# A new written-out order per engine for the main loop and the expert stage of a four-layer model on eight cores

## The chip, the cores and the metric

One Trainium2 chip, all 8 NeuronCores, one launch. The metric is the device time of the slowest core in microseconds. Each core runs the same program on its own data order, and nothing is exchanged between cores. All arithmetic is float32, but for the 0/1 marks of the ranking (bfloat16).

## The reference, cut to what matters

`x` is 32 sequences of 32 tokens with 128 features (1024 tokens), `cond_1024` one vector per sequence. Four layers follow each other:

```python
# layer 0: attention with 16 heads of 64, then 8 experts that each pick their 128 best tokens of all 1024
shift = silu(t) @ W_ada.T + b_ada
h = ln(x) * ln1_g + ln1_b + shift
q, k, v = split_heads(h @ Wqkv.T)                    # 16 heads of 64
q, k = ln(q) * qn_g + qn_b, ln(k) * kn_g + kn_b      # a norm per head
x = x + merge(softmax(q @ k.T / 8) @ v) @ Wout.T
gate = softmax(tok @ Wgate.T); vals, idx = top_k(gate.T, 128)
y = gelu(ln(tok[idx]) @ fc1s.T + b1s) @ fc2s.T + b2s; tok[idx] += y * vals
# layers 1 and 2: four stages  x = x + gate_k * ff_k(ln(x) * (1 + scale_k) + shift_k)
# layer 3: graph attention of each sequence over its first 20 tokens, twice, then relu and add
```

The ranking needs the gate of all 1024 tokens, so every core computes queries, keys and attention weights of all of them, but the rest only for its own 128.

## The kernel before, in words

The tokens are 8 groups of 128 (4 sequences); group 0 is the core's own one. A token's features lie on the 128 partitions when they are the input of a product (`hT`), and tokens lie on the partitions otherwise. The program is written per engine as plain instruction lists: each engine (TensorE `pe`, VectorE `dve`, ScalarE `act`, GpSimd `pool`, SyncE `sp`) runs its own list in order, and waits on semaphores where data comes from another engine or a buffer must be free. There is no scheduler; the order in each list is the schedule, and a wait holds all that stands behind it on that engine.

**Main loop.** Steps i = 0 to 8, on group g = i for the projection, g1 = i - 1 for the head norms' end and the scores, and g2 = i - 2 for softmax and gate.
- TensorE: `transpose_h` (line 1014) turns a normalised group around; `queries_keys` (1026) makes 512 of the 2048 query and key columns per call, four banks; `heads_T` (1039) transposes the scaled heads, 512 columns per call into two banks in turn (`tb(0)`, `tb(1)`); `scores` (1049) is 64 small products; `folded_values` (1062), `weights_T` (1073) and `logits` (1088, 1090) give the gate logits of a group without its attention output, as the output and gate weights are folded together (`w_u`).
- ScalarE: `square` (459) of each 512 columns, `head_log` and `head_power` (465, 471) that turn 8 heads' sums of squares into 1/std, `affine` (479, 487) that copies transposed heads to `qT` and `kT`, `exponent` (493), `copy_aT` (498), and the copies of own work.
- VectorE: `square_sum` (684), `scale_heads` (692), `affine_second` (707), `maximum` (714), `less_max` (721), `denominator` and its reciprocal (725, 728), `copy_u4` (698), `normalize` (659), `modulate` (666), `gate_logits` and `gate_probs` (737 to 761).
- GpSimd: `divide` (357), small constants, gates and biases of the later layers.

**Own work** (only for group 0: folding of weights, values, attention output, output product, gates of later layers, probabilities turned around) uses the same two banks as `heads_T`. TensorE gives it two slots in a step, `own_first(i)` before and `own_second(i)` after `scores`; ScalarE copies it out at the end of its step, before the last 8 heads' logarithm.

**Ranking.** `compare(g)` (765) marks for every own token, expert and token of group g whether the other probability is larger; `count` (1212) adds the marks by products with a ones column. Ties with an earlier own token are handled by `same` and `same_before` (868, 423). A token is picked when its count is below 128; `wgt` (911) is the probability then, else 0.

**Expert stage.** `expert_first(e)` (1223) and `expert_second(e)` (1239) are two layers of expert e for all own tokens; `hidden` (509) is the gelu between them. VectorE adds biases (`with_bias`, 874) and then `weigh` (880, 883) adds the weighted outputs. The counts stand before experts 3 and 5. The exponentials of the gate and the gelu need different tables of ScalarE, loaded by lines 541, 593, 596, 601, 603.

**Tail.** Four stages (1348 to 1373, VectorE 936 to 949), each a chain through all engines, with filler products (`stay_busy`, 1019) on TensorE while it waits; then the graph layer.

## Time and profile before

| | us |
|---|---|
| median of 3 runs (154.76 to 155.66) | 155.53 |
| the profiled execution's own time | 155.57 |
| its span on the slowest core (core 5; the cores have 150.2 to 153.8) | 153.8 |
| busy: TensorE / VectorE / ScalarE / GpSimd | 136.8 / 117.4 / 110.7 / 32.8 |
| TensorE's first product of step 0 / step 2 / step 7 | 13.97 / 30.62 / 84.42 |
| stage 0 of the tail starts on VectorE | 122.41 |

The span is from the first to the last instruction of one execution on its slowest core; the run's own time is 1.8 us longer. Products are pipelined on TensorE, so a busy TensorE is not one at its peak. The share of busy time is a mean over stages with different limits; each stage has to be read by itself.

### The profile page before, as it was taken

Reading aid. Unit: us, or ns where it says so; the run is one execution under the profiler, and the core shown is the slowest. Engines: PE = TensorE matmul, PEld = TensorE weight load, DVE = VectorE, ACT = ScalarE, POOL = GpSimd, SP = SyncE. Lnnn points to the kernel's source line nnn. Section 1 sums busy time; section 2 is a strip of 40 time slices with the busy share of each in tenths; the row PEclk is TensorE's granted clock in tenths of the full one; section 3 lists DMA queues with packets and bytes.
Section 4 is the critical chain, followed back from the end, with each engine's and each line's share of the span. In section 5 each row is a group of like instructions: output and inputs, shape, how many; then the busy total and the mean of one; then the engine's idle time right before and its main releaser. Section 6 shows DMA issues by size and latency. Waiting matters only on the chain.

```text
span 153.8 us, 4907 instructions; the slowest of 8 cores (150.2 to 153.8 us)
## 1 busy us (share of the span) xinstructions
PE 136.8 (89%) x1956; PEld 98.4 (64%) x1956; DVE 117.4 (76%) x265; ACT 110.7 (72%) x248; POOL 32.8 (21%) x59
## 2 busy tenths in 40 slices
PE   7699699999999999887899978886999999989982
PEld 5376285875655657446468556775999776666741
DVE  0364998996998998999999998899986823434493
ACT  3101599798799889599799795798899487776270
POOL 1202890302017042049250021115000101110000
PEclk9999999999999999999999999999999999999999
DMA  5699989900170610802700000000000000000000
GB/s 98 156 364 382 321 253 314 227 25 4 15 261 5 228 45 4 258 19 27 257 0 4 4 0 4 0 4 0 4 4 2 2 4 0 0 0 0 4 0 21
DMA packets 3919, 12.77 MB, mean 83 GB/s; under 512 B 692, under 2 KB 1208, under 8 KB 3640
## 3 DMA queue, kind: packets, MB, share of 16 engines
q1 hardware_dynamic: 3896, 12.45, 27.0%
q8 instruction: 16, 0.26, 0.7%
q14 instruction: 7, 0.06, 0.1%
HBM read 12.38 MB, written 0.07 MB: 81 GB/s over the span
## 4 chain that ended last, share of the span: by engine, by line
PE 45%; DVE 23%; issue 14%; ACT 12%; DMA 3%; POOL 1%; SPq 0%; ACTq 0%; DVEq 0%; POOLq 0%
PE PS_ALL L1026 7%; PE PS_ALL L1019 6%; PE PS_ALL L1239 4%; DVE ss L684 4%; PE PS_ALL L1252 4%; ACT sq L459 3%; PE PS_ALL L1039 3%; DVE qkn L692 3%; DVE cmp L765 3%; DMA x<-in_x 3%; ACT kT L487 3%; DVE smx L721 3%; PE PS_ALL L1223 2%; DVE mx L714 2%; PE PS_ALL L1373 2%
## 5 line engine op out<-in xcount | busy, mean ns | idle before, releaser
L1026 PE MATMUL PS_ALL<-wqk,hT 128*128 128x512 f32 x64 | 31.9, 599 | 1.5 <-DVE wqk L678 1.5
L684 DVE TENSOR_REDUCE ss<-sq 128x8 f32<-128x512 f32 x32 | 21.3, 680 | 4.0 <-ACT sq L459 3.7
L692 DVE TENSOR_TENSOR qkn<-PS_ALL,rstd 128x512 f32<-128x512 f32 x32 | 21.9, 686 | 2.3 <-ACT rstd L471 2.0
L459 ACT ACTIVATE sq<-PS_ALL 128x512 f32<-128x512 f32 x32 | 18.2, 591 | 4.6 <-PE PS_ALL L1026 4.3
L1039 PE MATMUL PS_ALL<-early,qkn 128*128 128x128 f32 x128 | 18.6, 277 | 1.4 <-DVE qkn L692 0.7
L1039 PEld LDWEIGHTS PS_ALL<-early,qkn 128*128 128x128 f32 x128 | 14.6, 143 | 7.7 <-issue 4.0
L487 ACT ACTIVATE kT<-PS_ALL,early 64x512 f32<-64x512 f32 x24 | 18.3, 766 | 0.1
L357 POOL TENSOR_TENSOR smx<-smx,rden 128x512 f32<-128x512 f32 x6 | 6.3, 1047 | 42.3 <-DVE rden L728 42.3
L1026 PEld LDWEIGHTS PS_ALL<-wqk,hT 128*128 128x128 f32 x64 | 10.3, 191 | 5.8 <-issue 3.6
L1019 PE MATMUL PS_ALL<-fc,early 128*128 128x256 f32 (+3 forms) x40 | 13.5, 440 | 0.0
L465 ACT ACTIVATE vpe<-ss,eps 128x8 f32<-128x8 f32 x32 | 9.5, 298 | 4.7 <-DVE ss L684 4.3
L479 ACT ACTIVATE qT<-PS_ALL,early 128x512 f32<-128x512 f32 x16 | 11.7, 773 | 1.1 <-PE PS_ALL L1039 1.0
L765 DVE TENSOR_TENSOR cmp<-wout_nat,padj 128x1024 bf16<-128x1024 f32 x8 | 10.5, 1320 | 0.1
L1049 PE MATMUL PS_ALL<-kT,qT 128*32 128x64 f32 x512 | 9.1, 221 | 0.4 <-ACT kT L487 0.4
L1049 PEld LDWEIGHTS PS_ALL<-kT,qT 128*32 128x32 f32 x512 | 7.7, 110 | 2.1 <-issue 1.1
L509 ACT ACTIVATE hid<-PS_ALL,early 128x128 f32<-128x128 f32 x32 | 8.9, 380 | 0.1
L1223 PE MATMUL PS_ALL<-gT,fc 128*128 128x128 f32 x64 | 8.7, 281 | 0.3 <-issue 0.3
L493 ACT ACTIVATE smx<-smx 128x512 f32<-128x512 f32 x8 | 5.1, 632 | 5.2 <-DVE smx L721 5.2
L1239 PE MATMUL PS_ALL<-fc,hid 128*128 128x128 f32 x64 | 8.7, 282 | 0.1
L1223 PEld LDWEIGHTS PS_ALL<-gT,fc 128*128 128x128 f32 x64 | 7.7, 191 | 0.7 <-issue 0.5
L1019 PEld LDWEIGHTS PS_ALL<-fc,early 128*128 128x128 f32 x40 | 6.4, 193 | 2.5 <-issue 1.9
L431 POOL TENSOR_TENSOR fxg<-x,gbias 128x128 f32<-128x128 f32 x4 | 1.8, 453 | 28.9 <-DVE x L928 16.2
(212 smaller groups left out, 270.4 us busy)
## 6 DMA issues: line engine op xcount, KB each, us to landing
fc<-in_fc SPq DMA_DIRECT2D x8, 512.0 KB, 5.5
mid_sb<-in_mid SPq DMA_DIRECT2D x1, 1666.0 KB, 16.1
rows_sb<-in_rows SPq DMA_DIRECT2D x1, 1286.0 KB, 20.1
wqk<-in_wqk SPq DMA_DIRECT2D x4, 256.0 KB, 7.7
mid_sb<-in_mid SPq DMA_DIRECT2D x1, 512.0 KB, 8.7
wout_nat<-in_wout_nat SPq DMA_DIRECT2D x1, 512.0 KB, 7.7
wv_nat<-in_wv_nat SPq DMA_DIRECT2D x1, 512.0 KB, 8.6
wv<-in_wv SPq DMA_DIRECT2D x1, 512.0 KB, 9.7
```

What stands on the lines that cost most here:

```text
L459: AC(sq[:, c % 2, :], qk_bank(c), ACT.Square).then_inc(sq_done, 1)
L479: AC(qT[:, rs, :], heads_bank(g, r).rearrange("p (r t) -> p r t", r=4), ACT.Identity, scale=col("qn_g"), bias=col("qn_b")).then_inc(t_copi ...
L487: last = AC(kT[hs, rs, :, par, :], heads_bank(g, r)[hs, :].rearrange("p (r b t) -> p r b t", r=4, t=N), ACT.Identity, scale=col("kn_g")[hs ...
L684: V.tensor_reduce(ss[:, 8 * c:8 * (c + 1)], sq[:, c % 2, :].rearrange("p (h d) -> p h d", d=HD), AX.X, ALU.add).then_inc(ss_done, 1)
L692: V.tensor_tensor(heads(qkn[:, cs]), heads(qk_bank(c)), over(rstd[:, 8 * c:8 * (c + 1)], 8, HD), ALU.mult).then_inc(qkn_done, 1)
L765: V.tensor_tensor(cmp[:, g, :, :], own_p[:, :, :], over(padj[:, g, :], E, P), ALU.is_lt).then_inc(cmp_done, 1)
L1019: M(out[:, 0:width], ident, fc1[:, 0, 0:width], start=True, stop=True, skip_group_check=True)
L1026: M(qk_bank(c), hT[:, P * g:P * (g + 1)], wqk[:, CH * c:CH * (c + 1)], start=True, stop=True).then_inc(qk_mm, 1)
L1039: last = TR(heads_bank(g, r)[:, P * j:P * (j + 1)], qkn[:, CH * r + P * j:CH * r + P * (j + 1)], ident)
L1049: last = M(S0[bs, :].rearrange("p (u r m) -> p u r m", u=2, m=N)[:, :, r, :], qT[:, r, bs], kT[:, r, b, :, :], start=True, stop=True)
L1223: last = M(bank(e % NQ)[:, P * c:P * (c + 1)], fc1[:, e, P * c:P * (c + 1)], gT[:, :], start=True, stop=True)
L1239: last = M(out_bank(e)[:, 0:D], hid[:, e % NHID, c, :], fc2[:, e, c, :], start=(c == 0 and e < E - 1), stop=(c == DC - 1))
```

## The change

**Head norms 16 at a time.** `head_log` and `head_power` take 16 heads, twice per group, and the power for heads 16 to 31 of group g1 is the first ScalarE instruction of the next step. **Tokens normalised up front.** GpSimd normalises groups 1 to 7 in place in its setup, and `transpose_h` comes two steps ahead. **Own work in fixed slots.** One bank, `tb(i % 2)`, holds both halves of a step's own work; `own_first(i)` stands between `queries_keys(g, 2)` and `logits`, and waits until the third affine copy has left that bank; `own_second(i)` is the end of the step on TensorE and on ScalarE. The own work itself comes a step earlier from step 4 on. `logits` run three groups behind. **Ranking.** The gate batches are (0), (1 to 3), (4 to 6), (7); ties go through `ordered`, a probability with a tie term made on GpSimd, in place of `same`; the counts are spread over the expert stage, group 7's last, just ahead of expert 7's second layer. **Expert stage.** New order; biases of experts 0 to 3 and 4, 5 are added in one pass each. ScalarE loads three tables in place of five. **Tail.** The shares of stages 1 to 3 are made within stages 0 to 2 (in place of a filler product) and copied by VectorE, which also takes the adjacency sums there; the mask offsets go to stages 2 and 3.

The diff, cut to its core (removed lines are mostly left out, as the code before stands above):

```diff
...
@@ -74,11 +74,11 @@
 NADA = MID["gate0"][0]
 CHUNKS = [2, 2, 1, 2]
 HIDDEN = [D * c for c in CHUNKS]
-BATCHES = [(0, 3), (3, 6), (6, 7), (7, G)]
+BATCHES = [(0, 1), (1, 4), (4, 7), (7, G)]
+BATCH_OF = [n for n, (a, b) in enumerate(BATCHES) for _ in range(a, b)]
 AHEAD = 3
...
+    def normalize(g):
+        pool.wait_ge(rstd1_done, 1 + sum(g >= last for _, last in STATS))
+        PS(x[:, g, :], x[:, g, :], mv1[:, g, 0:1], rstd1[:, g:g + 1], ALU.subtract, ALU.mult).then_inc(xn_later, 1)
...
         pool.wait_ge(wscale_done, (c + 1) // 2)
         PT(w, w, wmean[:, 8 * c:8 * (c + 1)].unsqueeze(2).to_broadcast([P, 8, HD]), ALU.subtract).then_inc(wc_done[c % 2], 1)
     nc.gpsimd.memset(kT[:, :, :, :, :], 0.0).then_inc(own_zero, 1)
     token_rstd(1)
+    normalize(2)
+    token_rstd(2)
+    for g in range(AHEAD, G):
+        normalize(g)
     nc.gpsimd.memset(attnT_own[:, :, :], 0.0).then_inc(own_zero, 1)
     nc.gpsimd.memset(gw[:, :, :, :], 0.0).then_inc(gzero, 1)
     nc.gpsimd.memset(kv[:, :, :, :, :, :], 0.0).then_inc(gzero, 1)
...
     for i in range(2, G + 1):
...
+        if i == 2:
+            pool.wait_ge(wu_done, 1)
             for k in range(4):
                 PS(shift[:, k, :], ada_raw[:, k, 0, :], col(f"shift{k}"), 0.0, ALU.add, ALU.add).then_inc(shift_done, 1)
...
+            pool.wait_ge(v_mm, 2)
+            pool.wait_ge(ptie_done, 1)
+            PT(ordered[:, :, :], tri.unsqueeze(1).to_broadcast([P, E, P]), over(ptie[:, :], E, P), ALU.mult).then_inc(ordered_done, 1)
+            pool.wait_ge(ordered_done, 1)
+            PT(ordered[:, :, :], ordered[:, :, :], over(prob[:, 0, :], E, P), ALU.add).then_inc(ordered_done, 1)
         if i == 6:
...
-    def head_log(g, c):
-        hs = slice(8 * c, 8 * (c + 1))
-        act.wait_ge(ss_done, 4 * g + c + 1)
+    def head_log(g, n):
+        hs = slice(16 * n, 16 * (n + 1))
+        act.wait_ge(ss_done, 4 * g + 2 * n + 2)
         AC(vpe[:, hs], ss[:, hs], ACT.Ln, scale=1.0 / HD, bias=eps0[:, 0:1]).then_inc(vpe_done, 1)
-    def head_power(g, c):
-        hs = slice(8 * c, 8 * (c + 1))
-        act.wait_ge(vpe_done, 4 * g + c + 1)
-        need(act, qkn_done, 4 * (g - 1) + c + 1)
+    def head_power(g, n):
+        hs = slice(16 * n, 16 * (n + 1))
+        act.wait_ge(vpe_done, 2 * g + n + 1)
+        need(act, qkn_done, 4 * (g - 1) + 2 * n + 2 if g else 0)
         AC(rstd[:, hs], vpe[:, hs], ACT.Exp, scale=-0.5).then_inc(rstd_done, 1)
...
+    for i in range(G):
         g, g1, g2 = i, i - 1, i - 2
...
+        if g1 >= 0:
+            head_power(g1, 1)
             affine(g1, 0)
...
         if g2 >= 0:
             exponent(g2)
         if g1 >= 0:
+            affine(g1, 1)
+        square(g, 0)
+        if i == 0:
+            scale_mean(3)
+        square(g, 1)
+        if g1 >= 0:
             affine(g1, 2)
...
+            affine(g1, 3)
+        head_log(g, 0)
+        head_power(g, 0)
+        square(g, 2)
+        square(g, 3)
+        own_first(i)
+        if g2 >= 0:
+            copy_aT(g2)
+        head_log(g, 1)
+        if i == 3:
             gate_exp(0)
...
+        if i == 6:
             gate_exp(1)
...
+        own_second(i)
+    head_power(G - 1, 1)
+    affine(G - 1, 0)
+    affine(G - 1, 1)
+    exponent(G - 2)
+    affine(G - 1, 2)
+    affine(G - 1, 3)
+    copy_aT(G - 2)
     exponent(G - 1)
     gate_exp(2)
     load_table(ACT.Gelu_apprx_tanh)
+    hidden(0)
+    hidden(1)
+    copy_aT(G - 1)
     hidden(2)
...
     load_table(ACT.Exp)
     gate_exp(3)
     load_table(ACT.Gelu_apprx_tanh)
...
+    for e in range(3, E):
         hidden(e)
...
     token_stats(range(*STATS[0]))
...
+    for i in range(G):
         g, g1, g2 = i, i - 1, i - 2
...
         if g2 >= 0:
             maximum(g2)
...
+        if g1 >= 0:
+            scale_heads(g1, 1)
+        if g2 >= 0:
+            less_max(g2)
+        if g1 >= 0:
+            scale_heads(g1, 2)
+            scale_heads(g1, 3)
+        if g2 >= 0:
+            denominator(g2)
+        if i + 1 < G:
+            modulate(i + 1)
+        if i == 4:
+            gate_probs(0)
+        if i == 7:
+            gate_probs(1)
             dve.wait_ge(rstd2_done, 1)
             V.tensor_scalar(xnm[:, :], x[:, 0, :], mv2[:, 0:1], rstd2[:, 0:1], ALU.subtract, ALU.mult).then_inc(xnm_done, 1)
...
         if g2 >= 0:
...
+            reciprocal(g2)
         if g1 >= 0:
             affine_second(g1)
...
+        square_sum(g, 0)
+        square_sum(g, 1)
+        if i < 2:
+            dve.wait_ge((d_x0, d_x)[i], 16)
+            token_stats(range(*STATS[i + 1]))
+        if i in (3, 4):
+            own_blocks((2 * i - 6, 2 * i - 5))
         if i == 6:
...
+            own_tokens()
+        if i == 7:
             compare(0)
...
+    b2s = lambda a, b: rows_sb[:, ROW["b2s"][0] + D * a:ROW["b2s"][0] + D * b]
+    def with_bias(a, b, out):
+        dve.wait_ge(fc2_mm, b)
+        V.tensor_tensor(y_sb[:, a:b, :].rearrange("p e d -> p (e d)"), out, b2s(a, b), ALU.add).then_inc(y_done, 1)
     def weigh(n, a, e):
@@ -882,50 +882,55 @@
             to = acc[:, :] if n % 2 else x[:, 0, :]
             V.scalar_tensor_tensor(to, a, wgt[:, e:e + 1], to, ALU.mult, ALU.add).then_inc(comb_done, 1)
+    scale_heads(G - 1, 1)
+    maximum(G - 2)
+    scale_heads(G - 1, 2)
+    less_max(G - 2)
+    scale_heads(G - 1, 3)
+    denominator(G - 2)
+    affine_second(G - 1)
+    reciprocal(G - 2)
+    compare(2)
+    copy_u4(G - 2)
     maximum(G - 1)
     less_max(G - 1)
...
+    dve.wait_ge(u4_mm, G)
     gate_logits(2)
...
+    copy_u4(G - 1)
     denominator(G - 1)
...
+    reciprocal(G - 1)
     dve.wait_ge(rden_done, G)
     V.tensor_tensor(by_head(smx[:, :]), by_head(smx[:, :]), over(rden[:, :], H, N), ALU.mult).then_inc(attn_done, 1)
...
+    compare(3)
     gate_probs(2)
     compare(4)
+    gate_logits(3)
     compare(5)
...
+    gate_probs(3)
...
+            dve.wait_ge(share_mm, k + 2)
+            V.tensor_copy(share[:, k + 1, 0:HIDDEN[k + 1]], LATER_SHARE[:, 0:HIDDEN[k + 1]]).then_inc(share_done, 1)
+        if k == 0:
+            dve.wait_ge(adj_done, 2)
+            V.tensor_reduce(cond[:, :], adjf[:, :].rearrange("p (k l) -> p k l", l=L), AX.X, ALU.add).then_inc(cond_done, 1)
+        if k == 1:
+            V.tensor_reduce(vb[:, :], adjw[:, :].rearrange("p (k l) -> p k l", l=L), AX.X, ALU.add).then_inc(vb_done, 1)
+            dve.wait_ge(cond_done, 1)
+            V.tensor_scalar(amask[:, :], cond[:, :], 0.0, None, ALU.is_gt).then_inc(amask_done, 1)
         dve.wait_ge(f_2, k + 1)
         V.tensor_tensor(ft[:, :], X[:, 0:D], gates[:, k, :], ALU.mult).then_inc(f_resm, 1)
...
         else:
-            need(pe, at_copied, g - 1)
+            own_read(g)
         for j in range(4):
             last = TR(heads_bank(g, r)[:, P * j:P * (j + 1)], qkn[:, CH * r + P * j:CH * r + P * (j + 1)], ident)
         last.then_inc(t_done, 1)
...
+    def own_first(i):
+        if i > 0:
+            pe.wait_ge(t_copied, 4 * i - 1)
+            pe.wait_ge(k_copied, i)
+        if i == 1:
+            for k in range(4):
+                shift_scale(k)
...
+    def count(g):
+        if g == 0:
+            pe.wait_ge(qkn_done, 4 * G)
+        pe.wait_ge(cmp_done, g + 1)
         for e in range(E):
...
+            last = M(COUNT[:, e:e + 1], cmp[:, g, e, :], one_b, start=(g == 0 and e == 0), stop=(g == G - 1), skip_group_check=True)
+        if g == G - 1:
+            last.then_inc(count_mm, 1)
     def expert_first(e):
         if e == 0:
...
+        g, g1, g2, g3 = i, i - 1, i - 2, i - 3
+        if g1 >= 0:
+            heads_T(g1, 0)
+        queries_keys(g, 0)
+        if g1 >= 0:
+            heads_T(g1, 1)
+        queries_keys(g, 1)
+        if g1 >= 0:
+            heads_T(g1, 2)
+            heads_T(g1, 3)
+        queries_keys(g, 2)
+        own_first(i)
+        if g3 >= 0:
+            logits(g3)
         if g2 >= 0:
             folded_values(g2)
+        queries_keys(g, 3)
+        if g1 >= 0:
+            scores(g1)
+        if g2 >= 0:
             weights_T(g2)
...
+        own_second(i)
+        if i + 2 < G:
+            transpose_h(i + 2)
+    heads_T(G - 1, 0)
+    logits(G - 3)
+    heads_T(G - 1, 1)
     folded_values(G - 2)
...
     heads_T(G - 1, 2)
+    expert_first(0)
     heads_T(G - 1, 3)
...
+    scores(G - 1)
+    weights_T(G - 2)
+    logits(G - 2)
+    folded_values(G - 1)
     expert_first(1)
...
     expert_first(2)
...
+    count(0)
+    count(1)
+    count(2)
+    weights_T(G - 1)
     expert_second(0)
...
+    logits(G - 1)
+    expert_second(1)
     expert_first(3)
...
+    count(3)
+    expert_second(2)
     expert_first(4)
...
+    expert_second(3)
     expert_first(5)
...
+    count(4)
+    expert_second(4)
+    expert_first(6)
+    count(5)
+    expert_second(5)
+    expert_first(7)
+    count(6)
+    expert_second(6)
+    count(7)
+    expert_second(7)
     def shared_first(k):
...
             M(stage_bank(k, c)[:, 0:P], mid(f"f1w{k}", c), fh[:, :], start=False, stop=True).then_inc(f_1, 1)
-        stay_busy(bank((k + 1) % 2), 1, P)
+        if k < 3:
+            later_share(k + 1)
+        else:
+            stay_busy(bank((k + 1) % 2), 1, P)
         need(pe, f_resm, k)
```

## Rows read from the trace of the kernel before

**Rows 1.** Stretch, length; busy PE, PEld, DVE, ACT, POOL (instructions); clock, DMA share, GB/s

```profile
42.34:51.76 9.42, 9.28 (x172) 5.86 (x170) 8.67 (x17) 8.84 (x22) 3.34 (x9) 1.00 0.39 132
...
84.42:94.89 10.47, 8.71 (x174) 6.09 (x173) 9.95 (x18) 8.20 (x19) 1.05 (x1) 1.00 0.01 3
94.89:108.17 13.28, 10.54 (x230) 9.09 (x230) 12.32 (x27) 10.86 (x21) 3.92 (x4) 1.00 0.00 1
108.17:122.41 14.24, 14.24 (x216) 13.44 (x209) 11.86 (x37) 12.20 (x30) 0.00 (x0) 1.00 0.01 3
```

**Rows 2.** Grouped lines of steps 3 to 7, forms apart (busy us, mean ns, idle before)

```profile
L692 DVE TENSOR_TENSOR qkn<-PS_ALL,rstd 128x512 f32<-128x512 f32 x20 | 13.7, 686 | 1.9 <-ACT rstd L471 1.7
L684 DVE TENSOR_REDUCE ss<-sq 128x8 f32<-128x512 f32 x20 | 13.3, 681 | 0.7 <-ACT sq L459 0.6
L487 ACT ACTIVATE kT<-PS_ALL,early 64x512 f32<-64x512 f32 x15 | 11.5, 765 | 0.1
...
L465 ACT ACTIVATE vpe<-ss,eps 128x8 f32<-128x8 f32 x20 | 5.9, 297 | 2.4 <-DVE ss L684 2.4
...
L471 ACT ACTIVATE rstd<-vpe 128x8 f32<-128x8 f32 x20 | 4.1, 207 | 0.3
L707 DVE TENSOR_SCALAR kT<-PS_ALL,early 64x512 f32<-64x512 f32 x5 | 4.1, 819 | 0.2
...
L765 DVE TENSOR_TENSOR cmp<-wout_nat,padj 128x1024 bf16<-128x1024 f32 x2 | 2.4, 1214 | 0.0
```

**Rows 3.** Timeline, two steps: start us, us, engine, instruction

```profile
29.60 0.69 DVE L684 TENSOR_REDUCE ss<-sq 128x8 f32<-128x512 f32 x1
...
57.99 1.28 DVE L684 TENSOR_REDUCE ss<-sq 128x8 f32<-128x512 f32 x2 [0.19 <-ACT sq L459]
...
67.21 0.21 ACT L503 ACTIVATE gsub<-gsub 128x24 f32<-128x24 f32 x1
```

**Rows 4.** Chain that ended last, in order of time, TensorE: start us, us

```profile
19.43 0.44 PE PS_ALL L1039 x4
...
30.79 0.86 PE PS_ALL L1026 x2
...
36.79 0.39 PE PS_ALL L1062 x32
...
38.92 1.03 PE PS_ALL L1049 x64
...
109.33 0.89 PE PS_ALL L1223 x8
...
118.36 0.38 PE PS_ALL L1212 x16
```

**Rows 5.** Timeline of the expert stage: gate probability, table load, activations

```profile
102.75 0.18 DVE L761 TENSOR_TENSOR padj<-prob,pstep 128x24 f32<-128x24 f32 x1
...
107.89 1.28 ACT L596 ACT_TABLE_LOAD   x1
...
109.19 1.14 ACT L509 ACTIVATE hid<-PS_ALL,early 128x128 f32<-128x128 f32 x4
```

**Rows 6.** Timeline of the weighting on VectorE

```profile
118.78 0.17 DVE L911 SCALAR_TENSOR_TENSOR wgt<-PS_ALL,prob 128x8 f32<-128x8 f32 x1 [0.98 <-PE PS_ALL L1212]
...
120.80 0.35 DVE L883 SCALAR_TENSOR_TENSOR x<-rows_sb,wgt,x 128x128 f32<-128x128 f32 x1
121.06 0.35 DVE L883 SCALAR_TENSOR_TENSOR xnm<-PS_ALL,wgt,xnm 128x128 f32<-128x128 f32 x1
...
122.02 0.35 DVE L928 SCALAR_TENSOR_TENSOR x<-PS_ALL,wgt,x 128x128 f32<-128x128 f32 x1
```

**Rows 7.** Timeline of the tail, stage 0: offset products and the wait for the second layer

```profile
126.28 0.57 PE L1355 MATMUL PS_ALL<-aoff,early 128*128 128x80 f32 x4
126.48 0.29 DVE L946 TENSOR_TENSOR ft<-PS_ALL,gates 128x128 f32<-128x128 f32 x1 [1.78 <-PE PS_ALL L1373]
```

**Rows 8.** Span and mean granted TensorE clock of core 4

```profile
core 4: 153.6 us, clock 0.978
```

557 lines of the change are left out of this document (201 added, 356 removed).

## The prediction

> **Names.** Step g works on token group g. QK c is the product of query/key columns 512c to 512c+511 (line 1026); sq c its square on ScalarE, ss c the head sum (684), sh c the scaling to qkn (692) on VectorE; hT r the four transposes of one 512-column piece (1039); aff2 is VectorE's share of the third affine copy (707). "Own" work is what only the core's own group needs.
>
> **What bounds the kernel now.** I read the stages first. In the loop no engine rests: in step 3 VectorE is busy 8.67 of 9.42 us, ScalarE 8.84, TensorE 9.28, and in step 7 VectorE 9.95 of 10.47 [rows 1]. So a step costs about VectorE's work plus 0.5 to 0.8 us, and a new order can win little there unless it takes work off VectorE. After the loop 27.5 us pass until stage 0 of the tail begins, with VectorE idle 3.4 us and TensorE idle 2.7 us, all of the latter ahead of 108.17 [rows 1].
> The prices come from the grouped lines: a 512-column pass of VectorE has 0.68 us, aff2 0.82, a comparison 1.21, a 512-column kT copy on ScalarE 0.77, a logarithm over 8 heads 0.30 [rows 2]. Durations overlap: two sums in a row take 1.28 us, so each costs 0.60 and hands over after 0.69 [rows 3]. A handover between engines is 0.03 to 0.05 us. On TensorE the chain of waits gives true intervals: QK 0.86, folded values 0.39, four transposes 0.44, scores 1.03, one half of an expert 0.89, 16 counting products 0.38 [rows 4]. Logits are 40 products like the 32 of folded values, 0.5.
>
> **What the change takes off the engines.** The 8-head logarithm and power come four times a step now, 16-head ones twice. No row has 16 heads; the gate's exponential over 24 columns takes 0.21 us [rows 3], no more than the power over 8 [rows 2], and the bound on the other side is a doubling to 0.60. I take 0.30 and 0.21, which frees about 1 us of ScalarE per step. The Trainium skill (ScalarE: Activation LUTs, What ACT_TABLE_LOAD costs) puts an ACTIVATE at a fixed part plus 0.833 ns per column, so 7 ns for eight more columns; the two rows agree with it.
> VectorE loses seven normalisations (128-column passes, 0.27 apart [rows 6], 1.9 us in all) to GpSimd, the 1.2 us equality test and 1.4 us of adjacency sums (these go to the tail), about 6 us with small items, and gets nothing big. But look where: steps 3 to 7 lose four normalisations and the adjacency sums, and get the fourth own transpose, a second gate batch and the expert input's normalisation. Their VectorE work stays at 50.3 us by my count, against 49.4 us busy now. The loop can win only VectorE's idle time, some 3 us over these steps.
>
> **Steps 0 and 1.** ss 3 of step 1 starts at 29.60 and ends at 30.3 now [rows 3]. With the change step 0 is shorter, because centring of columns 1024 to 1535 no longer waits behind the first sum. But step 1 puts 16 shift/scale and 16 gate-fold products (32 at the 0.11 us of a transpose, 3.5 us) ahead of QK 3, and I again come to 30.3. GpSimd's queue holds normalisation 2 behind the kT memset and the root, until 20.0; TensorE waits 2 us for it, and ScalarE's and VectorE's norms of step 0 cover that (sh 1 cannot start before 20.3); without this cover it would cost about 1 us.
>
> **The round of a step.** I follow one step from sh 1 to the next sh 1, as the new order links the engines.
> (a) VectorE: sh 1, less-max, sh 2, sh 3, denominator at 0.60, modulate 0.3, reciprocal 0.2, aff2 0.83: 4.35 us.
> (b) TensorE stands at its own-work slot, which uses the bank that aff2 reads. This is an added wait, in each step; behind it in the queue stand the own work, logits 0.5, folded 0.4, QK 3 0.86, scores 1.1, transposed weights 0.44, the second own half.
> (c) ScalarE has the copy of the second own half (0.5) AHEAD of the power for heads 16 to 31 (0.21), and sh 1 waits for that power: 0.8 us with handovers.
> The last of these ends the round, or VectorE's own sum if that is longer. Sums:
> step 2: 4.35 + (0.95 own + 0.4 + 0.86 + 1.1 + 0.44 + 0.95 + waits 0.15) + 0.8 = 10.0;
> step 3: VectorE 4.35 + two sums 1.2 + two own transposes 1.2 + gate 0.4 + u4 0.25 + sh 0 0.6 + two sums 1.3 = 9.3, then logarithm, gate exponential, two copies, power 1.35: 10.65;
> step 4: 4.35 + gate probabilities 1.0 (five dependent passes like 102.75's [rows 5]) + 1.2 + 1.2 + 0.25 + 0.6 + 1.3 = 9.9, then 1.1: 11.0;
> step 5: 4.35 + 0.95 + 0.5 + 0.4 + 0.86 + 1.1 + 0.44 + 0.95 + 0.8 = 10.4;
> step 6: 4.35 + 16 output products 1.8 + 0.5 + 0.4 + 0.86 + 1.1 + 0.44, then aT copy 0.55, logarithm, gate exponential, power 0.65: 10.65;
> step 7: 5.35 + 1.2 + two comparisons 2.4 + 0.25 + 0.6 + 1.3, then 0.55: 11.65.
> The first sh 1 (of step 2's round) waits for scores 1.1, 16 narrow value-fold products 1.4, their copy and the power after QK 3 of step 1 ends at 29.0: 32.1. The six rounds add 64.35, so sh 1 of the last group starts at 96.45.
>
> **The ending, from that sh 1.** sh 1, maximum, sh 2, less-max 2.5; exponential 0.55; three kT copies 2.35: scores of group 7 start at 5.5 and end at 6.6. TensorE has one expert half to cover this and waits 1.8 us, as the halves of experts 1 and 2 are queued behind the scores. Transposed weights, aT, logits 6, folded values: 8.6. Gate maximum and difference, u4, denominator, reciprocal, product: 10.95. ScalarE: gelu table 1.28 and two experts' activations (1.1 each [rows 5]) stand ahead of aT of group 7, which ends at 13.35; logits 7 at 13.9. Then activation 2, the exp table, one tiny exponential, the gelu table (2.6 us of loads): activation 3 ends at 18.2, where TensorE waits 0.6. From there it has eight expert halves 7.1, four counts 0.9 and the bias 0.24: expert 7 ends at 26.5, and the last count, queued just ahead of it, at 25.4.
> The weighting can begin only after the last count. Now it starts at 118.78 and its result is written at 122.37, 3.6 us for the weights and 11 passes 0.27 apart, with three experts' second halves beside it [rows 6]. It has 10 passes after the change, 3.3 us, with one second half beside it. So x is ready at 28.75, that is at 96.45 + 28.75 = 125.2, against 122.37: +2.8 us. Of this about 2 us is the weighting that lost its cover. Two table loads fewer do not pay for it, as TensorE is late here.
>
> **The tail.** Each of stages 0 to 2 gets a share product (0.25 to 0.45) in place of filler and a copy on VectorE, and stages 0 and 1 the adjacency sums. VectorE has a 1.78 us wait there [rows 7]; product behind the first layer 0.9, copy 0.4 (from nothing, if it fits in the wait, to the 0.68 of a 512-column pass), sum over 440 columns 0.61 at the rate of ss: 1.95, so 0.2 late in stage 0, about even in 1 and 2. The masks' offset products (four, 0.5 [rows 7]) move from stages 0 and 1 to 2 and 3, where each adds to TensorE's filler ahead of the next transpose: 0.4 in stage 2, next to nothing in stage 3. Sum +0.6, from +0.1 to +1.2.
>
> **Sum.** The profiled execution took 155.57 us around its span of 153.8, level with the median of 155.53. 155.6 + 2.8 + 0.6 = **159.0 us**. Leaving out VectorE collisions and refills makes such a sum rather short than long; errors in each round of 0.2 us give plus or minus 1.2.
>
> **Rivals.** I call anything beyond 1% (1.6 us) a difference, about what these runs can tell.
> *The waits hide (0.23).* If aff2 arrives before TensorE reaches the slot, and the second own copy before the square sums end, the rounds fall to VectorE's work (8.3, 9.9, 10.5, 8.3, 9.55, 12.0) plus today's 0.6: 62.15, 2.2 less, and 156.8 us. For it speaks that VectorE hides nearly everything now; against it, that its rounds for own work on TensorE (2, 5, 6) are 0.5 to 1.5 us shorter than the TensorE leg.
> *The ending is TensorE's work alone (0.16).* With that, if the sixteen expert halves (14.2 us), the counts and the last group's own chain fill TensorE from the last sh 1 on, 22 us of work and 2.7 of weighting give 24.7 in place of 28.75: 152.8, **faster**. It decides by activation 3: it must end by about 14.5 us after that sh 1, not 18.2. For it: TensorE has no idle after 108.17 now. Against: table loads and the exponential of the last gate batch stand ahead of it in ScalarE's queue.
> *The clock falls (0.08).* The new ending has TensorE gaps of 1.6 and 1.8 us. Core 4 ran at a mean granted clock of 0.978, which at its lower level (1.2 GHz) in place of 2.4 is some 7 us, with a span of 153.6 [rows 8]; core 5 stayed at 1.000. The same on the slowest core adds up to 2.6 us: 161.6. The Trainium skill (TensorE: Matmul & The Clock Gate, Part 1: The HAM clock gate) says that idleness takes the clock down and activity gives it back; core 4's row shows a lower clock, and no row here shows a gap that caused it.
>
> **How the numbers follow.** Forecast 0.53 (157.2 to 161.0), and the rivals 0.23, 0.16, 0.08. Slower by over 1%: 0.53 and 0.08, less a little: 0.60. Within 1%: 0.24. Faster: 0.16. The range runs from 153.8, which takes in the hidden waits and a partly filled ending, to 162.0, the clock.
>
> **What would show it.** Right: TensorE idle ahead of line 1141's or own-bank products with aff2 as releaser; sh 1 waiting for the power 0.5 to 1.4 us per step; a gap on TensorE before the last scores; wgt less than 2 us before the end of the last expert. Wrong: a step mean under 10.2 us, or VectorE busy over 95% in steps 3 to 7; activation 3 early; 16-head logarithms well over 0.30.

## The result, and the profile after the change

The change makes the kernel slower: 165.28 us median (163.86 to 179.97, 6 runs), against 155.49 (154.69 to 155.66, 6 runs) on the same chip; the ratio is 1.062, with a 95% interval of 1.057 to 1.067. Three runs of the kernel after are left out of the ratio, as the cores of one half of the chip were over 1% longer than the other half at a lower clock: 180.0 and 175.9 us (mean clocks of 0.77 to 0.80 on four and two cores) and 163.9 us. The profiled execution's span is 162.4 us on core 5; it was 153.8. The forecast was 159.0, its range ended at 162.0: the sign was right, the size too small by 6 us, outside the range.

A fixed point in each step finds where the time went: the end of its last square sum on VectorE, ss(step, 3). "x" is the end of the last weighting pass, the one that adds expert 7. On core 5, ss(2, 3) is the end of these rows, first before and then after (the second row holds two sums):

```profile
39.98 0.67 DVE L684 TENSOR_REDUCE ss<-sq 128x8 f32<-128x512 f32 x1
43.66 1.41 DVE L696 TENSOR_REDUCE ss<-sq 128x8 f32<-128x512 f32 x2
```

From each fixed point to the next, all in us:

| | first instruction to ss(0, 3) | to ss(1, 3) | to ss(2, 3) | to ss(7, 3) | to x | to the end | span |
|---|---|---|---|---|---|---|---|
| before, core 5 | 21.5 | 8.8 | 10.4 | 53.4 | 28.3 | 31.4 | 153.8 |
| before, core 7 | 18.3 | 8.8 | 10.4 | 53.4 | 28.3 | 31.4 | 150.7 |
| after, core 5 | 18.3 | 12.4 | 14.4 | 53.2 | 30.8 | 33.3 | 162.4 |
| after, core 7 | 17.9 | 10.7 | 10.0 | 53.0 | 30.8 | 33.2 | 155.7 |

Steps 3 to 7 take what they took, to 0.2 to 0.4 us. Core 5 loses 3.6 us in step 1, 4.0 in step 2, 2.5 in the ending and 1.9 in the tail, and has 3.4 back at the start and in the loop. Core 7 runs the same instructions and loses only 1.5 us in steps 1 and 2 together. The stretches of two microseconds show what differs. Core 5 (busy us of TensorE, its weight loads, VectorE, ScalarE, GpSimd, instructions in brackets; then TensorE's granted clock, DMA share, GB/s):

```profile
16.00:18.00 2.00, 0.13 (x1) 0.00 (x0) 1.79 (x4) 1.30 (x4) 1.72 (x4) 1.00 1.09 334
18.00:20.00 2.00, 1.67 (x6) 1.21 (x7) 1.97 (x4) 1.09 (x3) 0.27 (x1) 0.66 0.98 299
20.00:22.00 2.00, 2.00 (x7) 1.33 (x6) 0.44 (x2) 0.22 (x2) 0.00 (x0) 0.50 0.94 307
26.00:28.00 2.00, 2.00 (x20) 2.00 (x19) 1.97 (x10) 1.00 (x3) 0.98 (x2) 1.00 0.90 352
28.00:30.00 2.00, 2.00 (x36) 1.10 (x39) 0.21 (x2) 0.67 (x3) 1.89 (x3) 0.72 0.68 219
30.00:32.00 2.00, 2.00 (x49) 1.83 (x41) 1.42 (x3) 0.61 (x4) 2.00 (x4) 0.50 0.24 98
38.00:40.00 2.00, 2.00 (x9) 1.19 (x8) 0.30 (x2) 1.55 (x3) 1.52 (x3) 0.72 0.00 0
```

and core 7:

```profile
20.00:22.00 2.00, 2.00 (x12) 1.27 (x11) 0.71 (x2) 1.93 (x4) 0.00 (x0) 1.00 0.97 339
30.00:32.00 2.00, 2.00 (x14) 1.47 (x14) 1.65 (x3) 1.48 (x4) 2.00 (x2) 1.00 0.23 97
```

and core 5 of the kernel before:

```profile
28.00:30.00 2.00, 2.00 (x73) 1.76 (x72) 1.84 (x4) 1.70 (x7) 1.15 (x1) 1.00 0.86 216
```

The clock column tells it: on core 5 TensorE falls to its lower level (0.50, which is 1.2 GHz of 2.4) from about 18.6 to 22 us and from 28.9 to 39. Before the change it was at 1.00 on this core throughout. TensorE's queue on core 5 shows what stood ahead of each fall (start, us, tile, shape, count, idle before):

```profile
18.33 0.33 PE L1030 MATMUL PS_ALL<-early,x 128*128 128x128 f32 x1 [2.20 <-POOL x L364]
...
24.50 1.90 PE L1116 MATMUL PS_ALL<-siluT,mid_sb 128*128 128x4 f32 x16
26.26 1.93 PE L1121 MATMUL PS_ALL<-early,wout_nat 128*128 128x8 f32 x16
28.05 1.24 PE L1042 MATMUL PS_ALL<-wqk,hT 128*128 128x512 f32 x2
29.22 1.94 PE L1066 MATMUL PS_ALL<-kT,qT 128*32 128x64 f32 x64
31.09 3.60 PE L1128 MATMUL PS_ALL<-wg_blk,wv_nat 128*128 128x16 f32 x16
35.62 1.92 PE L1042 MATMUL PS_ALL<-wqk,hT 128*128 128x512 f32 x2
```

Ahead of the first fall TensorE had been idle, waiting for GpSimd's normalisation of tile 2. Ahead of the second it was busy without a gap, but with 16 products of 4 and 8 columns in a row. (The rows count instructions, and each float32 product is two of them, so x16 is 8 products. The counts of products ahead of this section, such as 16 shift/scale, 16 gate folds and 64 scores, are such instructions too; their prices are per instruction and hold.) In the low stretch QK takes 1.92 us instead of 1.02, the folded values 3.60 instead of 1.96. VectorE, the bound of the loop, then waits:

```profile
23.41 0.82 DVE L719 TENSOR_SCALAR kT<-PS_ALL,early 64x512 f32<-64x512 f32 x1 [2.97 <-PE PS_ALL L1056]
29.96 0.69 DVE L696 TENSOR_REDUCE ss<-sq 128x8 f32<-128x512 f32 x1 [1.79 <-ACT sq L477]
35.14 1.29 DVE L704 TENSOR_TENSOR qkn<-PS_ALL,rstd 128x512 f32<-128x512 f32 x2 [2.03 <-ACT rstd L489]
40.15 0.82 DVE L719 TENSOR_SCALAR kT<-PS_ALL,early 64x512 f32<-64x512 f32 x1 [1.85 <-PE PS_ALL L1056]
```

Seven of the eight cores of this one execution sort themselves by it. Step 1 takes 10.7, 10.8 and 11.0 us on the three cores at the full clock from 14 to 24 us, and 12.2 to 12.4 on the four with a fall at 18 to 22: the first fall costs 1.4 us. Step 2 takes 10.0 us on the three cores without a second fall and 14.4 to 14.6 on the four where it lasts about 10 us: 4.4 us. The eighth, core 6, has falls of about 3.4 us at 13 and at 26.5 us, and takes 11.4 and 10.5 us. The Trainium skill (TensorE: Matmul & The Clock Gate, Part 1: The HAM clock gate) says that the gate that follows TensorE's activity passes either the full clock or half of it, and nothing between; by that, the slices at 0.66 and 0.72, each next to one at 0.50, hold some of both. The same section of the Trainium skill says that one kernel can change its state at another moment from run to run; here it differed from core to core in one execution.

The ending on core 5 (wgt, the passes, x; it answers to [rows 6]), and TensorE's last count and last expert:

```profile
124.82 0.17 DVE L917 SCALAR_TENSOR_TENSOR wgt<-PS_ALL,prob 128x8 f32<-128x8 f32 x1 [1.83 <-PE PS_ALL L1233]
125.41 0.35 DVE L883 SCALAR_TENSOR_TENSOR x<-sq,wgt,x 128x128 f32<-128x128 f32 x1
125.87 0.35 DVE L883 SCALAR_TENSOR_TENSOR xnm<-sq,wgt,xnm 128x128 f32<-128x128 f32 x1
126.32 0.35 DVE L883 SCALAR_TENSOR_TENSOR x<-sq,wgt,x 128x128 f32<-128x128 f32 x1
...
128.79 0.35 DVE L933 SCALAR_TENSOR_TENSOR x<-PS_ALL,wgt,x 128x128 f32<-128x128 f32 x1
```

```profile
124.44 0.34 PE L1233 MATMUL PS_ALL<-consts_b,cmp 128*128 128x1 bf16 x8
...
124.95 1.06 PE L1264 MATMUL PS_ALL<-fc,hid 128*128 128x128 f32 x8
125.84 1.88 PE L1035 MATMUL PS_ALL<-fc,early 128*128 128x512 f32 x4
129.28 0.68 PE L1351 MATMUL PS_ALL<-tokens_of,share 4*128 4x128 f32 x4 [1.56 <-DVE x L933]
```

The passes are 0.46 us apart; they were 0.27 [rows 6]. The new code numbers them from 1 and kept the wait for n - 1, so each waits for the one just before it. Behind them TensorE idles 1.56 us, its clock falls a third time (0.82 in 130 to 132 us, 0.50 in the next two), and the wait of stage 0 for its second layer, 1.78 us before [rows 7], is now spread over a chain that ends at 134.76:

```profile
131.05 0.29 DVE L949 TENSOR_TENSOR gT<-PS_ALL,scale 128x128 f32<-128x128 f32 x1 [0.42 <-PE PS_ALL L1367]
133.60 0.41 DVE L952 COPY share<-PS_ALL 4x256 f32<-4x256 f32 x1 [2.26 <-PE PS_ALL L1209]
133.94 0.59 DVE L955 TENSOR_REDUCE cond<-adjf 128x40 f32<-128x440 f32 x1
134.76 0.29 DVE L961 TENSOR_TENSOR ft<-PS_ALL,gates 128x128 f32<-128x128 f32 x1 [0.23 <-PE PS_ALL L1379]
```

### The profile page after: what moved, and what is told of

Same layout as the page of the kernel before. It is cut to its first block, busy times and chain, and to the rows that moved or that the text cites. A ratio compares the mean times of both kernels' runs of the same rounds, so it can differ in the third digit from the quotient of the medians.

```text
span 162.4 us, 4833 instructions; the slowest of 8 cores (155.7 to 162.4 us)
## 1 busy us (share of the span) xinstructions
PE 142.0 (87%) x1940; PEld 99.9 (61%) x1940; DVE 113.8 (70%) x255; ACT 103.5 (64%) x214; POOL 41.3 (25%) x68
## 4 chain that ended last, share of the span: by engine, by line
PE 50%; DVE 19%; issue 11%; ACT 9%; DMA 5%; POOL 4%; SPq 0%; DVEq 0%; ACTq 0%
PE PS_ALL L1042 11%; PE PS_ALL L1056 5%; DMA wqk<-in_wqk 5%; DVE ss L696 3%; PE PS_ALL L1066 3%; PE PS_ALL L1035 3%; DVE qkn L704 3%; PE PS_ALL L1264 3%; ACT hid L527 2%; PE PS_ALL L1128 2%; PE PS_ALL L1245 2%; PE PS_ALL L1371 2%; PE PS_ALL L1089 1%; PE PS_ALL L1379 1%; PE PS_ALL L1223 1%
## 5 line engine op out<-in xcount | busy, mean ns | idle before, releaser
L1042 PE MATMUL PS_ALL<-wqk,hT 128*128 128x512 f32 x64 | 35.8, 649 | 0.6 <-POOL wqk L371 0.6
L1056 PEld LDWEIGHTS PS_ALL<-early,qkn 128*128 128x128 f32 x128 | 16.2, 150 | 13.0 <-issue 7.6
L1056 PE MATMUL PS_ALL<-early,qkn 128*128 128x128 f32 x128 | 20.2, 292 | 2.6 <-DVE qkn L704 1.6
L477 ACT ACTIVATE sq<-PS_ALL 128x512 f32<-128x512 f32 x32 | 18.2, 594 | 6.5 <-PE PS_ALL L1042 6.1
L497 ACT ACTIVATE qT<-PS_ALL,early 128x512 f32<-128x512 f32 x16 | 12.4, 775 | 4.8 <-PE PS_ALL L1056 4.8
L1035 PE MATMUL PS_ALL<-fc,early 128*128 128x256 f32 (+3 forms) x34 | 12.4, 470 | 0.0
L1042 PEld LDWEIGHTS PS_ALL<-wqk,hT 128*128 128x128 f32 x64 | 10.8, 208 | 2.7 <-POOL wqk L371 1.8
L1066 PE MATMUL PS_ALL<-kT,qT 128*32 128x64 f32 x512 | 10.2, 232 | 1.7 <-ACT kT L505 1.7
L719 DVE TENSOR_SCALAR kT<-PS_ALL,early 64x512 f32<-64x512 f32 x8 | 6.6, 819 | 5.2 <-PE PS_ALL L1056 5.0
L516 ACT COPY aT<-PS_ALL 128x512 f32<-128x512 f32 x8 | 4.7, 593 | 6.6 <-PE PS_ALL L1089 6.6
L784 DVE TENSOR_TENSOR cmp<-wout_nat,padj 128x1024 bf16<-128x1024 f32 x7 | 8.4, 1213 | 0.1
L1264 PEld LDWEIGHTS PS_ALL<-fc,hid 128*128 128x128 f32 x64 | 7.8, 191 | 1.1 <-ACT hid L527 0.6
L483 ACT ACTIVATE vpe<-ss,eps 128x16 f32<-128x16 f32 x16 | 4.9, 308 | 4.5 <-DVE ss L696 4.3
## 6 DMA issues: line engine op xcount, KB each, us to landing
wv_nat<-in_wv_nat SPq DMA_DIRECT2D x1, 512.0 KB, 10.5
wv<-in_wv SPq DMA_DIRECT2D x1, 512.0 KB, 11.5
```

The source lines that it names most:

```text
L477: AC(sq[:, c % 2, :], qk_bank(c), ACT.Square).then_inc(sq_done, 1)
L497: AC(qT[:, rs, :], heads_bank(g, r).rearrange("p (r t) -> p r t", r=4), ACT.Identity, scale=col("qn_g"), bias=col("qn_b")).then_inc(t_copi ...
L1035: M(out[:, 0:width], ident, fc1[:, 0, 0:width], start=True, stop=True, skip_group_check=True)
L1042: M(qk_bank(c), hT[:, P * g:P * (g + 1)], wqk[:, CH * c:CH * (c + 1)], start=True, stop=True).then_inc(qk_mm, 1)
L1056: last = TR(heads_bank(g, r)[:, P * j:P * (j + 1)], qkn[:, CH * r + P * j:CH * r + P * (j + 1)], ident)
L1066: last = M(S0[bs, :].rearrange("p (u r m) -> p u r m", u=2, m=N)[:, :, r, :], qT[:, r, bs], kT[:, r, b, :, :], start=True, stop=True)
```

## The experiments

Theory 1: steps 0 to 2 are lost to TensorE's clock, which falls behind idle time and behind rows of narrow products, and the tail partly so. Theory 2: the waits that the new order adds cost the time, and the clock is incidental. For each run the fixed points above are given where they decide.

### Fillers: does the clock fall, and what does it cost?

e1_fill0 adds five products at the end of step 0. e2_fill1 puts the same product between the narrow ones of step 1, four in the own slot and two among the folded values, and e3_fill01 does both:

```
+                if i == 0:
+                    for _ in range(5):
+                        M(tb(0), ident, wqk[:, 0:CH], start=True, stop=True, skip_group_check=True)
                 if i + 2 < G:
                     transpose_h(i + 2)
```

> The kernel of the change with five filler products (128x512, into a bank that nothing reads, 0.43 us each at the full clock) between QK(0, 3) and the transpose of tile 2, so that TensorE works while it waits for GpSimd's normalisation of tile 2. Theory 1 (the loss of steps 0 to 2 is TensorE's clock, which falls after the idle of 15.1 to 18.3 us and again after the block of 4- and 8-column products in step 1): the granted clock stays at its full level between 18 and 22 us, where it was 0.66 and 0.50; that gives back about 1.5 us of the time (1.7 us of TensorE's work were lost in those four microseconds), and the second fall, 28 to 40 us, stays. Theory 2 (the waits of the new order, own slot, second own copy and aff2, cost the time, and the clock costs nothing that counts): no change, or up to 0.4 us slower where the fillers delay the transpose.

> The kernel of the change with four filler products (128x512) among the 32 shift/scale and gate-fold products of step 1 and two among the 16 products that fold the values: six, 2.6 us of TensorE's work at the full clock. Theory 1: the clock between 28 and 40 us, 0.50 to 0.72 before, is at its full level; TensorE lost 5.1 us of work there, the fillers take 2.6, so that 1.5 to 3 us of the time come back. Theory 2: the fillers only lengthen the step whose own slot everything waits for, and the kernel is 2 to 2.6 us slower.

> Both sets of fillers in the kernel of the change. Theory 1: the clock is at its full level through steps 0 to 2, the square sum (2, 3) ends 3 to 4.5 us earlier than in the kernel of the change (45.07 us there, 40.65 in the kernel before), and the time falls by as much, to 161 to 162.5 us. Theory 2: 2 to 3 us slower than the change alone.

Measured: 167.46, 166.14 (ratio 1.075, 1.068 to 1.082) and 167.44 us (1.082, 1.077 to 1.088). On the clock theory 1 was right in every slice: with e1_fill0 it is 1.00 from 18 to 26 us on all eight cores, with e2_fill1 from 26 to 44 us on all eight, with e3_fill01 in both. On the time it was wrong, and the reason is a price of mine. A 128x512 product is two instructions and 0.86 us [rows 4], not 0.43; so the fillers cost twice what I wrote. Core 5 of e3_fill01, the last row being the slice of two microseconds that stood at 0.72:

```profile
24.97 1.06 PE L1116 MATMUL PS_ALL<-siluT,mid_sb 128*128 128x4 f32 x8
25.88 1.10 PE L1144 MATMUL PS_ALL<-wqk,early 128*128 128x512 f32 x2
26.83 0.95 PE L1116 MATMUL PS_ALL<-siluT,mid_sb 128*128 128x4 f32 x8
...
28.00:30.00 2.00, 2.00 (x12) 1.37 (x11) 0.58 (x1) 0.00 (x0) 1.89 (x3) 1.00 0.64 151
```

Step 2 takes 11.7 us on every core: 10.0 and two fillers of 0.86, where the change had 14.4 on half of them. Step 1 takes 16.0 to 16.7: four fillers stand in its own slot, and five in place of at most 3 us of idle time. The fillers bought back 1.4 and 4.4 us and cost 7. In e1_fill0, with no idle time ahead of it, the second fall came on seven cores and lasted 10 us or more on six of them, so the block needs no idle time before it.

### The converse, in the kernel before

The four groups of the gate fold and the shift/scale products, which stand in five places, are put together in step 1:

```
                 if i == 1:
-                    fold_gate(0)
+                    for j in range(4):
+                        fold_gate(j)
+                    pe.wait_ge(hT_done, 3)
+                    for k in range(4):
+                        shift_scale(k)
                 queries_keys(g, 3)
```

> The kernel before, in which one thing alone is changed: its shift/scale and gate-fold products, which stand there in five places of step 1, are put in one block ahead of QK(1, 3), as the change has them; one wait (for the modulated tile 2) is added ahead of the shift/scale products. Theory 1: the clock falls to its lower level behind the block, as it does after the change, and 1.5 to 3 us are lost before the end of step 2. Theory 2: the block as such costs what it delays QK(1, 3) by, under 1 us, and no clock falls.

Measured: 158.43 us, ratio 1.026 (1.019 to 1.032). Nothing else of the change is in it, and the clock falls on seven of eight cores. Core 1:

```profile
22.96 1.92 PE L1107 MATMUL PS_ALL<-early,wout_nat 128*128 128x8 f32 x16
24.74 1.93 PE L1098 MATMUL PS_ALL<-siluT,mid_sb 128*128 128x4 f32 x16
26.52 1.18 PE L1026 MATMUL PS_ALL<-wqk,hT 128*128 128x512 f32 x2
27.63 1.94 PE L1049 MATMUL PS_ALL<-kT,qT 128*32 128x64 f32 x64
```

```profile
26.00:28.00 2.00, 2.00 (x24) 1.17 (x28) 0.70 (x2) 0.56 (x2) 0.41 (x1) 0.86 0.89 333
28.00:30.00 2.00, 2.00 (x63) 1.83 (x56) 1.63 (x3) 1.24 (x6) 0.00 (x0) 0.50 0.86 348
```

Scores take 1.94 us and not 1.10. Step 1 is 9.7 to 9.8 us long on seven cores instead of 8.8 (the block ahead of QK(1, 3)) and step 2 12.0 to 12.2 on six instead of 10.4; the one core whose clock stays up in these steps has 10.6. Theory 2 gave no fall and under 1 us. The same products, in five places, left the clock at 1.00 on all eight cores here in the kernel before; in one block they make it fall. The falls last 3.4 us on six of the seven cores, not 10.

### The ending: passes and counts

e5_two_in_flight changes `need(dve, comb_done, n - 1)` to `n - 2`. e6_counts_early has that and

```
+            for g in range(4, G):
+                count(g)
             expert_second(4)
             expert_first(6)
-            count(5)
             expert_second(5)
             expert_first(7)
-            count(6)
             expert_second(6)
-            count(7)
             expert_second(7)
```

with the passes of experts 0 to 3 ahead of the bias pass of experts 4 and 5.

> The kernel of the change with one number changed: a weighting pass waits for the pass before the last instead of the last one. Both theories: the eight passes, 0.38 to 0.46 us apart in the kernel of the change and 0.27 in the kernel before, go back to about 0.27 apart, so that the stretch from the weights of the experts to x takes 3.4 us instead of 4.3; the time falls by about 0.9 us, and nothing ahead of it moves. If the spacing is not set by that wait, the passes stay 0.4 us apart and the time doesn't change.

> The wait of e5_two_in_flight, and beside it counts 4 to 7 in one piece ahead of the second product of expert 4 (their last marks are written at 118 us; the last count stood at 124.4), with the weighting passes of experts 0 to 3 and the bias row ahead of the bias pass of experts 4 and 5. If the last count, put just ahead of expert 7, is what makes the ending late: the passes now lie beside experts 4 to 7, and x comes 0.7 to 1 us behind the end of expert 7's product instead of 3.2 us, which is 2 to 2.5 us less than in the kernel of the change; TensorE's idle ahead of stage 0 shrinks below 1 us and its clock there stays up on more cores, which shortens stage 0 by up to 1.5 us. If TensorE's own work sets the ending, no more than e5 gives.

Measured: 163.47 us (160.72 to 165.13) and 161.02 (157.16 to 172.94). In e5_two_in_flight the passes are 0.26 us apart, and x comes 29.5 us behind ss(7, 3) instead of 30.8. In e6_counts_early it comes at 28.3 on seven cores, as on six cores of the kernel before. Its core 7:

```profile
113.34 0.94 PE L1234 MATMUL PS_ALL<-consts_b,cmp 128*128 128x1 bf16 x32
114.32 0.17 DVE L916 SCALAR_TENSOR_TENSOR wgt<-PS_ALL,prob 128x8 f32<-128x8 f32 x1 [0.91 <-PE PS_ALL L1234]
...
120.19 1.88 PE L1036 MATMUL PS_ALL<-fc,early 128*128 128x512 f32 x4
120.46 0.35 DVE L934 SCALAR_TENSOR_TENSOR x<-PS_ALL,wgt,x 128x128 f32<-128x128 f32 x1 [0.89 <-PE PS_ALL L1265]
```

The weights are ready six microseconds ahead of x; the last pass waits for nothing but expert 7. So the 2.5 us were 1.3 for the wait and 1.2 for the place of the counts, with the order of passes that goes with it; the two were changed together. With the gap gone, the clock stays at 1.00 from 120 to 140 us on all cores, and the tail takes 32.2 to 32.3 us, where the change had 33.1 to 34.7 on the seven cores with a fall there and 32.0 on the one without.

### The second own copy and the power

e8_power_first moves `head_power(g, 1)` ahead of `own_second(i)` on ScalarE.

> The kernel of the change with one move on ScalarE: the second power of a step goes ahead of the step's second own copy, not behind it. The prediction's leg (c) said that a copy of the own work ahead of the power holds up the scaling of the heads. If so, a round of steps 3, 4 and 6 shortens by 0.2 to 0.5 us and the time by 1 to 2 us. If VectorE's own work sets the rounds of steps 3 to 7 (what the trace of the change shows: no wait there), the rounds stay within 0.1 us; only step 2, where VectorE waited 0.35 us (core 7) to 2 us (core 5) for that power behind the copy of the folded values, gets shorter, by 0.3 to 1 us.

Measured: 165.41 us (162.91 to 165.57). ss(2, 3) to ss(7, 3) takes 52.8 to 54.9 us, no shorter than the 52.8 to 53.2 of the change, and step 2 is 10.0 us on the four cores at the full clock there, as it was. The 0.35 us that VectorE waits for the power in step 2 (core 7 of the change) is gone, and nothing comes of it. Leg (c) of the prediction is refuted for steps 3 to 7.

### Moving and splitting

e12_transpose_later puts `transpose_h(2)` behind QK(1, 0), and e14_split puts QK(1, 3) between the shift/scale products and `fold_gate()`. e9_spread takes both groups out of the own slot, into the scores' bank:

```
                 own_second(i)
+                if i == 0:
+                    for k in range(4):
+                        shift_scale(k)
                 if i + 2 < G:
                     transpose_h(i + 2)
...
                 queries_keys(g, 0)
+                if i == 1:
+                    fold_gate(range(0, 4))
                 if g1 >= 0:
                     heads_T(g1, 1)
                 queries_keys(g, 1)
+                if i == 1:
+                    fold_gate(range(4, PAIRS))
```

> The kernel of the change with the transpose of tile 2 put behind QK(1, 0) of step 1 instead of at the end of step 0, so that the head transposes (0, 0) don't stand behind GpSimd's normalisation of tile 2. Theory 1: TensorE's idle of 2.2 to 3 us in step 0 gets 0.5 to 1 us shorter (the next thing it waits for is the scaled heads (0, 0)), and the first fall of the clock, which is on five of eight cores between 18 and 22 us, is seen on fewer; where it is gone, ss(1, 3) comes 10.7 us or less behind ss(0, 3), not 12.2. The fall of step 1 stays as it is. If the idle of 1.4 us that is left is enough for the clock to fall, the step takes 12 us as before.

> The kernel of the change with QK(1, 3) put between the 16 shift/scale products and the 16 gate folds of step 1. Theory 1, first part (the block delays QK(1, 3)): ss(1, 3) comes about 1.8 us sooner, 9 us behind ss(0, 3) at the full clock where it was 10.7. Theory 1, second part (a long block of narrow products lets the clock fall): with two 512-column products inside it, the clock falls later, for less long or on fewer cores than the four of eight that had a fall of 8 to 10 us. But gate folds, scores and folded values now follow each other with no wide product between, a narrow block of 4.5 us; if that is what counts, the clock falls there and the gain is given back.

> The kernel of the change with the 32 shift/scale and gate-fold products taken out of the own slot of step 1: the shift/scale products stand ahead of the transpose of tile 2, in TensorE's idle time of step 0, the gate folds in two halves behind QK(1, 0) and QK(1, 1), all in the scores' bank; ScalarE's three copies of them move ahead of its third square, and the first scores wait for them. Theory 1, as the first four runs leave it (narrow products in one block, and idle time, let the clock fall: 1.4 us a core for the fall of step 0, 4.4 us for the fall of step 1; at the full clock the order itself costs 1.9 us in steps 0 to 1, most of it QK(1, 3) behind the block): the clock stays at its full level on most cores and ss(1, 3) comes 10 us or less behind ss(0, 3), where it was 10.7 to 12.4, and ss(2, 3) 10 us behind that on all cores, where it was 10.0 or 14.4: the time falls by 4 to 6 us. If not the block but the number of narrow products in the step makes the clock fall, step 2's 14.4 stays on some cores, and the gain is 1 to 2 us.

Measured: 166.18 us, 165.48 (ratio 1.061, 1.054 to 1.068) and 163.95 (1.059, 1.050 to 1.068). Each did at the full clock what it should, and none won the time:
- e12: step 1 takes 9.9 us, not 10.7, on the two cores without a fall. On the others the fall only moves, from 18 to 22 us to 24 to 31 (38 on one core), onto the block.
- e14: step 1 takes 8.9 us, not 10.7, but step 2 11.5, not 10.0: gate folds, scores and folded values in a row hold up the next group. Five cores still have a fall of about 10 us, and there step 2 takes 16.3 us.
- e9: step 2 takes 9.4 to 9.5 us on seven cores, step 1 10.5 at the full clock. Of the 4 to 6 us that I expected hardly anything came: on three cores the clock still falls at 18 to 20 us, now behind the shift/scale products (1.84 us) and 0.5 to 0.8 us of idle time, VectorE waits 2.98 us in step 1 for the transposes that now stand behind the folds (1.28 in the change, core 7), and all eight tails have a fall (33.2 to 35.9 us).

### All of it together

e11_spread_tuned is e9_spread with the transpose of e12, the ending of e6, and the statistics of tiles 3 to 7 in VectorE's wait of step 1. e13_spread_tail also puts the adjacency sums ahead of the share copies and the graph offsets under the wait for the activation. e15_filler adds one line ahead of the first scores, where TensorE idled:

```
                 if g == 0:
+                    M(tb(0), ident, wqk[:, 0:CH], start=True, stop=True, skip_group_check=True)
                     pe.wait_ge(wg_done, 2)
```

and e16_filler_halves also does half of the folded values behind QK(2, 0).

> All that the runs so far point to, in the kernel of the change: the narrow products spread (as in e9_spread), the transpose of tile 2 behind QK(1, 0), the statistics of tiles 3 to 7 ahead of VectorE's share of the affine step 0 (where VectorE waited 3 us), two weighting passes in flight and the counts early (as in e6_counts_early). By the sum of the stretches at the full clock: ss(0, 3) at 17.8, then 9.5, 9.5 and 53.1 us to ss(7, 3), 28.3 to x, 32.3 to the end: 150.5 us of span, as the kernel before (150.7 on its cores without a fall). Theory 1: 154 to 156.5 us, within 1% of the kernel before. If the order's own waits cost the time, it stays above 158 us.

> e11_spread_tuned with the tail mended: the adjacency sums ahead of the share copies on VectorE (the copy and the sum made stage 0 0.35 us late), and the graph offsets ahead of the product that waits for the activation in stage 3, not between stages (stage 3's transpose was 0.4 us late behind them). Expected: x to the end of the span 31.5 us (32.3 in e6_counts_early, 31.4 in the kernel before), so 0.8 us less than e11_spread_tuned, and at or just under the kernel before: a ratio of 0.99 to 1.005. If the clock still falls on the slowest core, 1.01 to 1.02.

> e13_spread_tail with one filler product (128x512, two instructions, 0.86 us at the full clock, into a bank that nothing reads) in the 1.38 us that TensorE idles ahead of the first scores, waiting for ScalarE's copies of the gate fold. If that idle time together with the scores and the folded values behind it is what lets the clock fall at 28 to 34 us on four of the eight cores of e13_spread_tail's profile (ss(2, 3) then comes 12.7 or 11.2 us behind ss(1, 3), otherwise 9.5): fewer cores show the fall, and the time is 0.5 to 1.5 us under e13_spread_tail, a ratio of 0.99 to 1.00. If only the narrow products count: as e13_spread_tail.

> e15_filler, and the 16 folded-value products halved: eight behind the first scores, eight behind QK(2, 0), with ScalarE's copy of them behind its power and its first affine pass of step 2. If the narrow products behind the scores let the clock fall: no fall between 26 and 36 us, ss(2, 3) 9.5 to 10 us behind ss(1, 3) on all cores, spans 150.5 to 152.5 us, a ratio of 0.98 to 0.995 to the kernel before. If the copy between the head transposes of step 2 holds TensorE up: ss(2, 3) 10 to 10.5 us behind ss(1, 3) everywhere, and no gain.

| | median us | ratio, interval | step 1 | step 2 | to x | to the end | cores with a fall at 22 to 40 us |
|---|---|---|---|---|---|---|---|
| e11 | 160.65 | | 9.8 to 10.2, one 13.5 | 9.5 to 12.7 | 28.3 | 32.3 | 5 |
| e13 | 157.73 | 1.005, 1.001 to 1.009 | 9.8 to 10.2 | 9.5 to 12.7 | 28.3 | 32.0 | 4 |
| e15 | 154.27 | 0.996, 0.993 to 0.999 | 9.8 to 10.4 | 9.4 | 28.3 | 32.0 | 0 |
| e16 | 156.11 | 1.011, 1.004 to 1.017 | 9.8 to 10.6 | 10.0 | 28.3 | 32.0 | 0 |

(The kernel before had medians of 155.90 beside e11 and e13, and of 155.18 beside e15 and e16. x comes up to 1.5 us later on one to three cores of each, as on cores 0 and 4 of the kernel before; all of these have a fall of the clock at 90 to 107 us.) e13 and e15 differ by one product. Core 2 of e13, then core 7 of e15, the last row of each being the slice of 30 to 32 us:

```profile
26.35 1.10 PE L1075 MATMUL PS_ALL<-kT,qT 128*32 128x64 f32 x64 [1.38 <-ACT wg_blk L535]
27.38 2.39 PE L1139 MATMUL PS_ALL<-wg_blk,wv_nat 128*128 128x16 f32 x16
...
30.71 1.91 PE L1049 MATMUL PS_ALL<-wqk,hT 128*128 128x512 f32 x2
...
30.00:32.00 2.00, 2.00 (x7) 1.28 (x6) 1.29 (x2) 1.23 (x4) 2.00 (x6) 0.50 0.28 108
```

```profile
24.67 1.12 PE L1070 MATMUL PS_ALL<-wqk,early 128*128 128x512 f32 x2 [0.16 <-ACT kT L505]
25.80 1.10 PE L1076 MATMUL PS_ALL<-kT,qT 128*32 128x64 f32 x64
26.83 1.96 PE L1140 MATMUL PS_ALL<-wg_blk,wv_nat 128*128 128x16 f32 x16
...
29.21 1.02 PE L1049 MATMUL PS_ALL<-wqk,hT 128*128 128x512 f32 x2
...
30.00:32.00 2.00, 2.00 (x13) 1.40 (x12) 1.77 (x5) 2.00 (x5) 1.71 (x6) 1.00 0.18 76
```

The filler is free, since it fills a wait; where it is missing, idle time and narrow products together lower the clock. It holds beyond the one execution with a trace: in all runs of e13 the mean clock was at or under 0.98 on 44 of 104 cores, in those of e15 on 13 of 96, and in those of the kernel before beside e15 on 14 of 136. With it the folded values need no halving: e16 keeps the clock too, and its copy between the head transposes costs 0.6 us in step 2, as its expectation had for the bad case. The mended order, e15_filler, is level with the kernel before (0.4% under it). So the order costs nothing once the clock, the ending and the places of the narrow products are mended, and it wins nothing either. The mending of the tail missed its size: it won 0.3 us, not 0.8. The expectations for the whole were mixed, too: e11 was above the 154 to 156.5 us expected, as the clock still fell on five cores.

## Why the prediction was wrong

- **Steps 3 to 7: the bound right, the rounds too long.** "The loop can win only VectorE's idle time" holds, but even that was not won: 53.4 us went to 53.2 on core 5, VectorE's busy time in them from 50.25 to 49.36, so its idle time rose from 3.1 to 3.9. The logarithm of 16 heads takes 0.308 us and the power 0.216, as taken. The rounds summed to 54.35 for steps 3 to 7 and measured 52.6 from sh 1 to sh 1. VectorE waits for the power 0.47 us in all of steps 3 to 7 (core 7), not "0.5 to 1.4 us per step": leg (c) is no cost. The step says "sh 1 waits for that power"; it is sh 2, as the first 16 heads contain sh 1. In the loop the rival "The waits hide" was the better description: it had 62.15 for the six rounds, and core 7 took 62.4.
- **Steps 0 and 1, put at no net change ("I again come to 30.3"): the step that failed.** First, the 3.5 us of narrow products were rightly priced, but their place ahead of QK 3 costs 1.9 us of step 1 at the full clock (8.8 to 10.7). I came to 30.3 for the end of the step by the clock of the trace, and it was 30.7, although the first product came at 11.55 us and not at 13.97. That head start is not the change's: over the cores of the kernel before, the first product lies between 9.3 and 14.0 us. Only 0.8 us of it belongs to the change, as step 0 is that much shorter, which I had. Second, the price of TensorE's work in steps 0 to 2 was taken at the full clock. I had TensorE's wait for GpSimd right in length, and it is true that ScalarE and VectorE "cover that", but nothing keeps TensorE's clock up meanwhile. The fall behind it costs 1.4 us, and the one behind the block 4.4, on four cores of eight each, and the kernel's time is that of the slowest core. GpSimd's own pass is part of this wait: 0.79 us each, where VectorE had a median of 0.34 (128x128, one tensor and two per-partition columns as inputs). The Trainium skill (GPSIMD Engine Reference, 4.1 Engine selection) calls GpSimd about twice slower for two-input work and about level for one-input work; this pass reads one tensor and took 2.3 times as long.
- **The rival "the clock falls"** (chance 0.08) had the mechanism, but in the ending and at 2.6 us, with idle gaps as its only cause. Core 4 of the kernel before [rows 8] had such a fall at 14 to 18 us, and its step 1 took 9.8 us, not 8.8; I read its mean and not its slices.
- **The ending: too short by 2.2 us, and level only by luck.** From sh 1 of the last group: scores 5.6 (5.5), logits 14.5 (13.9), activation 3 at 18.95 (18.2), expert 7 at 27.8 (26.5), x at 30.9 (28.75). The "+2.8" for x set this sum against the kernel before, where x came 29.7 us behind that sh 1 (92.68 to 122.37): the ending by itself was forecast 0.9 shorter and became 1.2 longer, and the +2.8 stood in a sh 1 taken 3.8 us later than in the kernel before (96.45 against 92.68). On core 7, with no fall ahead of it, sh 1 is 1.9 us later. So loop rounds that were too long made up for an ending that was too short. I had the last count, 1.2 us by e6_counts_early. I missed that passes numbered from 1 with a wait for n - 1 can't overlap: 1.3 us. From ss(7, 3) to x these two are the 2.5 us of the table, near the 2 us that I put on the weighting without cover.
- **The tail, +0.6: right at the full clock** (31.4 to 32.0 on the one core without a fall, 32.3 in e6_counts_early), by the two places named: stage 0's sum and copy, and offsets. The offsets delay stage 3's transpose by 0.4 us, while stage 2 is 0.1 shorter. On core 5 the clock adds 1.3.
- **Sum.** Forecast +3.4. Core 5: 3.2 sooner at the start, then +3.6, +4.0, -0.2, +2.5, +1.9, together +8.6; the first of these is mostly the early first product. Without falls the change is at 154.6 us of span by core 7 and a tail of 32.2, 3.9 over the same core before. The forecast of +3.4 is near that, but partly by luck: it left out the 1.9 us of step 1, and the terms behind step 1 were 1.1 us too long together. What took the time out of the range is the clock.

## What to carry over

When work is regrouped, price its place twice: once for what it delays, once for what TensorE's clock does behind it; look at the granted clock in short stretches on every core, not at its mean. A long row of narrow products can lower it as idle time does, even with TensorE busy all along: spread them between wide ones, and put a filler only where TensorE waits anyway. A counter-based wait must be read with its numbering: from 0 to 1 took away the overlap of a whole chain.

## What the runs showed of the hardware

TensorE's clock fell behind 16 float32 products (32 instructions) of 4 and 8 columns that left no gap (busy 2.00 of 2.00 us in the slice before), in this kernel and, with the block alone, in the kernel before (busy 1.87 and 2.00 of 2.00 us in the two slices before). It also fell behind idle time of 2.2 us on four of eight cores, and five wide fillers there kept it up on all eight. Cores with the same queue in the same execution differ: of eight, three kept the full clock through the block, four lost it for 10 us and one for 3.4. The kernel's time is that of the slowest of eight, so a fall on one core is enough: by core, the spans of e13_spread_tail at a mean clock over 0.99 have a median of 150.6 us, and 153.6 at 0.97 to 0.98. What decides between a fall of 3.4 us and one of 10, and why cores differ, stays open.
